# Last mixture of experts: split down weights stationary, 512 activation columns moving

## The chip, the cores and the metric

The program runs on one NeuronCore of one Trainium2 chip. Its engines are TensorE (PE, with its weight loads as PEld), VectorE (DVE), ScalarE (ACT), GpSimd (POOL) and SyncE (SP, which here only issues DMAs). The metric is the device time of one execution in microseconds; the number to predict is the median over runs of the changed kernel.

## What is computed

A two-layer language-model tower on 2048 tokens of width 128: token features, attention, a mixture of experts, a second attention with a latent path, and last the block that the change is in:

```python
y = o.transpose(0, 2, 1, 3).reshape(b, n, d) @ Wo
gate = jax.nn.softmax(y @ gate_W + gate_b, axis=-1)
hid = jax.nn.gelu(jnp.einsum('bnd,edf->bnef', y, W1) + b1)
eo = jnp.einsum('bnef,efd->bned', hid, W2) + b2
out = jnp.einsum('bned,bne->bnd', eo, gate)
```

There are 8 experts with 512 hidden features each, all are computed for every token, weighted by the softmax gate and summed; the result is added to the residual `h`. Everything is float32.

## The kernel before

The program is written by hand, one instruction stream per engine; an engine waits for counts of semaphores (`wait_ge`), and the order on each engine is the order of the code. Tokens lie in `NB` = 16 blocks of 128; the last stage works on `NG` = 4 groups of `GB` = 4 blocks, 512 tokens. `E2` = 8 experts, `NC2` = 4 chunks of 128 hidden features. An *expert step* below is one expert of one group; there are 32. All streams unroll group 0; the other groups are a hardware loop (`Fori`), on TensorE without the last group, which is unrolled again.

The up projection (`up`, L1511) holds the weights stationary and moves 512 token columns. Its operands are split: fp32r is a float32 whose low bits are dropped for a faster matmul, so a factor is kept as a high part (rounded to fp32r) and a low part (what is left), and three products high x high, low x high and high x low are summed in PSUM, one bank for each chunk `f`. The down projection (`down`, L1521) is the other way round: the activations are stationary, four blocks of 128 tokens, and the weights move, in plain f32:

```python
for u in range(GB):
    for f in range(NC2):
        last = pe.matmul(bank[4 + e % 2][:, u * P:(u + 1) * P], hidf[:, e % 2, f, u * P:(u + 1) * P], w2f[:, e, f, :],
                         start=(f == 0), stop=(f == NC2 - 1))
```

So tokens end on partitions, and the gate of a token is a scalar per partition. ScalarE turns each up bank into `hidf` by a gelu with bias (`hiddenf`, L706). VectorE (`experts2`, L1099) multiplies each block by its gate column and adds it to `acc`, four operations per step:

```python
for u in range(GB):
    b = GB * grp + u
    last = dve.scalar_tensor_tensor(acc[:, u, :], bank[4 + e % 2][:, u * P:(u + 1) * P], g2[:, b, e:e + 1],
                                    h[:, b, :] if e == 0 else acc[:, u, :], ALU.mult, ALU.add)
```

TensorE's order is up(0, 0), and then in every step the up block of the next expert and the down block of this one. So ScalarE has a whole down block for its gelus, and the two PSUM banks 4 and 5 alternate between experts. In the first two steps of group 0 the gates are also transposed (`weights_transposed`, L1532, eight transposes for each half of the blocks), copied by ScalarE to `g2T` (L718), multiplied with the expert biases (`second_biases`, L1540) and added to `h` by VectorE (L1105). SP stores `acc` after each group (`store`, L356). GpSimd has no work in this stage. The weights `w1f` and `w2f` arrive much earlier.

## Time and profile before

| | |
|---|---|
| median of 3 runs | 829.61 us (828.52 to 829.72) |
| profiled execution, from the first to the last instruction (span) | 824.0 us |
| the same execution's whole time | not listed; 829.61 - 824.0 = 5.6 us lie outside the span if it was like the median |
| busy TensorE / weight loads | 695.3 / 586.2 us |
| busy VectorE / ScalarE / GpSimd | 463.1 / 382.1 / 204.4 us |

Times are counted from the start of the span. Matmuls are pipelined, so their durations overlap: how long a block of them takes is read from start to start. A group's row shows line, engine, operation, output and inputs, shapes and count, then the busy time and the mean of one in ns, then the idle time of the engine just before and what ended it. A name that ends in `_r` or a type `fp32r` is the fp32r view of a tile. `arena` and `big` are two large buffers from which most tiles of this stage are cut.

### The profile page before, as it was taken

To read this page: it belongs to the slowest core of one execution; us is meant where nothing else is said; L and a number is where in the kernel's file an instruction comes from. 1 tells how busy PE (TensorE), PEld (TensorE's weight loads), DVE (VectorE), ACT (ScalarE), POOL (GpSimd) and SP (SyncE) were. 2 spreads that over 40 slices of the span, in tenths; PEclk is the share of its full clock that TensorE was granted. 3 is DMA by queue.
4 is the path that set the end of the run, shared out by engine and by line. 5 is a ranking of instruction groups with operands and counts; after the bars stand their busy time and mean duration, and the time that the engine had idled before them with its cause. 6 is when DMAs were issued, how large, how long until landed. Compare 5 with 4: busy or idle time off the path is not lost.

```text
span 824.0 us, 14828 instructions
## 1 busy us (share of the span) xinstructions
PE 695.3 (84%) x4762; PEld 586.2 (71%) x4762; DVE 463.1 (56%) x1165; ACT 382.1 (46%) x1159; POOL 204.4 (25%) x321
## 2 busy tenths in 40 slices
PE   2779789999979677518999988688889999999997
PEld 1449678888867576416777777445569999999997
DVE  5746556666635699965899997367732111121112
ACT  2257444545426476513554444156653344344432
POOL 1221001010113466645344331167710000000000
PEclk9999999999968799859999999569979999999999
DMA  6000232323140000000000000000000000000000
GB/s 209 20 1 0 84 112 97 125 83 118 60 193 1 1 0 1 0 0 1 1 1 0 1 0 0 1 2 0 0 1 2 1 14 1 1 13 0 14 1 14
DMA packets 21459, 24.18 MB, mean 29 GB/s; under 512 B 3757, under 2 KB 18216, under 8 KB 21160
## 3 DMA queue, kind: packets, MB, share of 16 engines
q1 hardware_dynamic: 21416, 23.62, 8.3%
q8 instruction: 25, 0.41, 0.2%
q14 instruction: 18, 0.15, 0.1%
HBM read 8.94 MB, written 1.05 MB: 12 GB/s over the span
## 4 chain that ended last, share of the span: by engine, by line
PE 48%; DVE 25%; issue 12%; ACT 7%; POOL 6%; DVEq 1%; DMA 1%; SPq 0%; POOLq 0%; ACTq 0%
PE psum L1528 14%; ACT arena L559 4%; PE psum L1181 4%; PE psum L1517 4%; PE psum L1518 4%; PE psum L1519 4%; DVE arena L941 3%; PE psum L1209 3%; DVE arena L998 2%; DVE big L936 2%; PE psum L1359 2%; DVE big L1015 2%; PE psum L1374 1%; PE psum L1214 1%; PE psum L1225 1%
## 5 line engine op out<-in xcount | busy, mean ns | idle before, releaser
L712 ACT ACTIVATE big<-psum,b1f 128x512 f32<-128x512 f32 x128 | 86.6, 688 | 106.9 <-PE psum L1519 106.8
L1528 PEld LDWEIGHTS psum<-big 128*128 128x128 f32 x1024 | 118.9, 192 | 2.5
L1528 PE MATMUL psum<-big 128*128 128x128 f32 x1024 | 119.5, 275 | 0.0
L1114 DVE SCALAR_TENSOR_TENSOR arena<-psum,arena 128x128 f32<-128x128 f32 x112 | 31.6, 345 | 138.9 <-PE psum L1528 138.9
L380 POOL TENSOR_TENSOR var_eps<-mv,eps 128x1 f32<-128x1 f32 x32 | 6.1, 190 | 193.1 <-DVE mv L778 193.1
L1517 PE MATMUL psum<-xT_all_r,big_r 128*128 (+1 forms) x128 | 53.4, 417 | 0.3 <-DVE arena L1070 0.3
L597 ACT ACTIVATE big<-big 128x128 f32<-128x128 f32 x128 | 37.7, 295 | 28.1 <-DVE big L936 28.1
L1518 PE MATMUL psum<-xT_all_r,big_r 128*128 (+1 forms) x128 | 50.7, 396 | 0.0
L1519 PE MATMUL psum<-wm_r,big_r 128*128 (+1 forms) x128 | 50.6, 396 | 0.0
L559 ACT ACTIVATE arena<-psum,arena 128x128 f32<-128x128 f32 x128 | 44.9, 379 | 9.2 <-DVE arena L859 8.7
L1374 PEld LDWEIGHTS psum<-big 128*128 128x128 f32 x256 | 34.7, 200 | 15.3 <-issue 14.6
L1309 PE MATMUL psum<-xT_all,wm 128*128 128x256 f32 (+1 forms) x128 | 35.0, 422 | 10.3 <-ACT big L588 9.9
L1209 PE MATMUL psum<-ident,arena 128*128 128x128 f32 x256 | 35.2, 294 | 10.1 <-ACT arena L559 6.4
L1359 PE MATMUL psum<-big,arena 128*128 128x512 f32 (+1 forms) x96 | 42.9, 530 | 0.0
L429 POOL TENSOR_TENSOR big<-big,gamma 128x1024 f32<-128x1024 f32 x16 | 37.7, 2357 | 19.6 <-DVE big L936 19.6
L1209 PEld LDWEIGHTS psum<-ident,arena 128*128 128x128 f32 x256 | 32.3, 205 | 14.2 <-issue 8.4
L785 DVE TENSOR_SCALAR xhat<-h,mv,rstd 128x128 f32 (+1 forms) x48 | 21.4, 445 | 34.5 <-POOL rstd L382 22.0
L1138 PE MATMUL psum<-ident,xhat 128*128 128x128 f32 x48 | 14.7, 307 | 30.4 <-DVE xhat L785 30.4
L551 ACT ACTIVATE arena<-psum 128x512 f32<-128x512 f32 x16 | 9.5, 596 | 63.2 <-PE psum L1225 63.2
L1309 PEld LDWEIGHTS psum<-xT_all,wm 128*128 128x128 f32 x128 | 25.2, 209 | 16.4 <-ACT big L588 6.6
L1318 PEld LDWEIGHTS psum<-wm,big 128*128 128x128 f32 x256 | 33.9, 207 | 3.8 <-ACT big L588 2.8
L1318 PE MATMUL psum<-wm,big 128*128 128x128 f32 x256 | 33.8, 290 | 2.6 <-ACT big L588 2.6
(270 smaller groups left out, 1671.0 us busy)
## 6 DMA issues: line engine op xcount, KB each, us to landing
arena<-big SPq DMA_DIRECT2D x16, 512.0 KB, 3.2
arena<-big SPq DMA_DIRECT2D x16, 256.0 KB, 2.7
big<-w1f_dram SPq DMA_DIRECT2D x1, 2048.0 KB
big<-w2f_dram SPq DMA_DIRECT2D x1, 2048.0 KB
arena<-xT_all SPq DMA_DIRECT2D x16, 64.0 KB, 1.8
out_dram<-arena SPq DMA_DIRECT2D x4, 256.0 KB, 2.3
wkv<-L_attn_Wkv_dram SPq DMA_DIRECT2D x1, 512.0 KB, 4.8
wm<-w1m_dram SPq DMA_DIRECT2D x1, 512.0 KB
```

Of the source, the lines that this page charges most:

```text
L429: pool.tensor_tensor(yg[:, u], ym[:, u], gamma[:], ALU.mult).then_inc(g["yg"], 1)
L559: e = act.activation(probs[:, v, odd, tile, :], bank[2 + odd][:, tile * P:(tile + 1) * P], ACT.Exp, bias=negmax[:, v, odd, tile:tile + 1], ...
L712: act.activation(hidf[:, e % 2, f, :], bank[f], ACT.Gelu_apprx_tanh, bias=b1f[:, e, f:f + 1]).then_inc(g["hf"], 1)
L1209: pe.matmul(bank[2 + odd][:, tile * P:(tile + 1) * P], posTs[:, v, 2 * tile + odd, :], ident[:], start=(tile == 0), stop=False, skip_group ...
L1309: last = pe.matmul(bank[pair % 2][:, e % 2 * 2 * P:(e % 2 + 1) * 2 * P], w1m[:, e, :], xT_all[:, bass.ds(2 * t, 2), :], start=True, stop=True)
L1318: last = pe.matmul(bank[2 + 2 * half + e // 4][:, e % 4 * P:(e % 4 + 1) * P], hid[:, 1 - u, e, half * P:(half + 1) * P], w2m[:, e, :], sta ...
L1359: last = pe.matmul(dst, queries[:, u, :], keys.rearrange("p h r -> p (h r)"), start=False, stop=True, skip_group_check=True)
L1374: pe.matmul(bank[5][:, hd * (D1 + 1):(hd + 1) * (D1 + 1)], pT1[:, u, hd * P:(hd + 1) * P], v1[:, b, hd, :], start=True, stop=True)
L1517: pe.matmul(bank[f], w1f_hi[:, cols], y_hi[:, span, :], start=True, stop=False)
L1518: pe.matmul(bank[f], w1f_lo[:, cols], y_hi[:, span, :], start=False, stop=False)
L1519: pe.matmul(bank[f], w1f_hi[:, cols], y_lo[:, span, :], start=False, stop=True).then_inc(g["hf_psum"], 1)
L1528: last = pe.matmul(bank[4 + e % 2][:, u * P:(u + 1) * P], hidf[:, e % 2, f, u * P:(u + 1) * P], w2f[:, e, f, :], start=(f == 0), stop=(f = ...
```

## The change

The down projection gets the form of the up projection. `w2f` is split per expert: ScalarE writes the high part `w2f_hi` (`second_weights`), GpSimd the low part. The gelu writes a single f32 buffer `hidf`; its high part `hid_hi` is made by VectorE for chunks 0 and 2 and by ScalarE for chunks 1 and 3, its low part `hid_lo` by VectorE (`halves`). `down` is twelve matmuls with the weights stationary and 512 tokens moving, so its result has features on partitions and tokens on columns. The gate of a token is then a value per column: SP writes `g2T` to a DRAM buffer and reads, for each step, one expert's 512 gates back to all 128 partitions (`gate_rows`, four slots). VectorE multiplies the PSUM bank by that and adds it to `accT` (`weigh`, one step late: after the halves of the next expert). After a group, TensorE transposes `accT` back (`back`, after the next group's second up block) and VectorE adds `h` (`finish`). The bias matmuls move from steps 0 and 1 to steps 2 and 3. The next gelu of a chunk waits for the low part of the chunk before it (`hid_lo`), since `hidf` is single.

The diff without the renamed semaphores of earlier stages (several one-shot semaphores there are merged into counters with the same waits):

```diff
+        hidf = arena[:, 4096:6144].rearrange("p (f n) -> p f n", f=NC2)
+        accT = arena[:, 6144:6656]
+        weighted = arena[:, 6656:7168]
+        gate_rows = arena[:, 7168:9216].rearrange("p (s n) -> p s n", s=GB)
...
-        hidf = big[:, 0:4096].rearrange("p (v f n) -> p v f n", v=2, f=NC2)
+        w2f_hi = split[:, 0:4096].rearrange("p (e f n) -> p e f n", e=E2, f=NC2)
+        w2f_lo = split[:, 20480:24576].rearrange("p (e f n) -> p e f n", e=E2, f=NC2)
+        hid_hi = split[:, 4096:8192].rearrange("p (v f n) -> p v f n", v=2, f=NC2)
+        hid_lo = split[:, 16384:20480].rearrange("p (v f n) -> p v f n", v=2, f=NC2)
+        gates_dram = nc.dram_tensor("gates_by_expert", (E2, NB * P), F32, kind="Internal").ap()
...
+                sp.wait_ge(g["g2T"], 2)
+                sp.dma_start(gates_dram, g2T).then_inc(g["ld_moe1"], 16)
+                sp.wait_ge(g["ld_moe1"], 80)
+
                 def store(grp):
                     sp.wait_ge(g["out_acc"], grp + 1)
-                    sp.dma_start(out[bass.ds(GB * grp, GB)].rearrange("b p n -> p b n"), acc[:]).then_inc(g["stored"], 16)
-                store(0)
-                with sp.Fori(1, NG) as grp:
-                    store(grp)
+                    sp.dma_start(out[GB * grp:GB * grp + GB].rearrange("b p n -> p b n"), acc[:]).then_inc(g["stored"], 16)
+                for grp in range(NG):
+                    for e in range(E2):
+                        n = E2 * grp + e
+                        if n >= 4:
+                            sp.wait_ge(g["weighted"], n - 3)
+                        sp.dma_start(gate_rows[:, e % 4, :], gates_dram[e, GB * P * grp:GB * P * (grp + 1)].partition_broadcast(P)).then_inc(g[f"gate_in{e % 4}"], 16)
+                        if grp > 0 and e == 5:
+                            store(grp - 1)
+                store(NG - 1)
...
+                for e in range(E2):
+                    pool.wait_ge(g["w_hi"], NB + e + 1)
+                    pool.tensor_tensor(w2f_lo[:, e], w2f[:, e], f32(w2f_hi[:, e]), ALU.subtract).then_inc(g["w_lo"], 1)
...
+                def second_weights(e):
+                    act.activation(w2f_hi[:, e], w2f[:, e], ACT.Copy).then_inc(g["w_hi"], 1)
+
                 def hiddenf(grp, e):
+                    n = E2 * grp + e
                     for f in range(NC2):
-                        n = NC2 * (E2 * grp + e) + f
-                        act.wait_ge(g["hf_psum"], n + 1)
-                        if f == 0 and (e >= 2 or later(grp, 1)):
-                            act.wait_ge(g["eo_psum"], E2 * grp + e - 1)
-                        act.activation(hidf[:, e % 2, f, :], bank[f], ACT.Gelu_apprx_tanh, bias=b1f[:, e, f:f + 1]).then_inc(g["hf"], 1)
-
+                        act.wait_ge(g["hf_psum"], NC2 * n + f + 1)
+                        if e > 0 or later(grp, 1):
+                            act.wait_ge(g["hid_lo"], NC2 * n - NC2 + f + 1)
+                        act.activation(hidf[:, f, :], bank[f], ACT.Gelu_apprx_tanh, bias=b1f[:, e, f:f + 1]).then_inc(g["hf"], 1)
+                        if f % 2 == 1:
+                            act.wait_ge(g["hf"], NC2 * n + f + 1)
+                            if f == 1 and (e >= 2 or later(grp, 1)):
+                                act.wait_ge(g["eo_psum"], n - 1)
+                            act.activation(hid_hi[:, e % 2, f, :], hidf[:, f, :], ACT.Copy).then_inc(g["hid_hi_act"], 1)
+
+                second_weights(0)
                 for e in range(E2):
                     hiddenf(0, e)
                     if e < 2:
                         act.wait_ge(g["g2T_psum"], e + 1)
                         act.activation(g2T[:, 8 * P * e:8 * P * (e + 1)].rearrange("p (a n) -> p a n", a=2), psum[0:E2, 6:8, :],
                                        ACT.Copy).then_inc(g["g2T"], 1)
+                    if e + 1 < E2:
+                        second_weights(e + 1)
...
+                def halves(grp, e):
+                    n = E2 * grp + e
+                    if e >= 2 or later(grp, 1):
+                        dve.wait_ge(g["eo_psum"], n - 1)
+                    for f in range(NC2):
+                        if f % 2 == 0:
+                            dve.wait_ge(g["hf"], NC2 * n + f + 1)
+                            dve.tensor_copy(hid_hi[:, e % 2, f, :], hidf[:, f, :]).then_inc(g["hid_hi_dve"], 1)
+                            dve.wait_ge(g["hid_hi_dve"], 2 * n + f // 2 + 1)
+                        else:
+                            dve.wait_ge(g["hid_hi_act"], 2 * n + f // 2 + 1)
+                        dve.tensor_tensor(hid_lo[:, e % 2, f, :], hidf[:, f, :], f32(hid_hi[:, e % 2, f, :]), ALU.subtract).then_inc(g["hid_lo"], 1)
+
+                def weigh(grp, e):
+                    n = E2 * grp + e
+                    dve.wait_ge(g["eo_psum"], n + 1)
+                    dve.wait_ge(g[f"gate_in{e % 4}"], 32 * grp + 16 * (e // 4) + 16)
+                    if e == 0 and later(grp, 1):
+                        dve.wait_ge(g["accT_psum"], grp)
+                    if e > 1 or (e == 1 and later(grp, 1)):
+                        dve.wait_ge(g["acc"], (E2 - 1) * grp + e - 1)
+                    dve.tensor_tensor(accT if e == 0 else weighted, bank[4 + e % 2], gate_rows[:, e % 4, :], ALU.mult).then_inc(g["weighted"], 1)
+                    if e > 0:
+                        dve.wait_ge(g["weighted"], n + 1)
+                        dve.tensor_tensor(accT, accT, weighted, ALU.add).then_inc(g["acc"], 1)
+
+                def finish(grp):
+                    dve.wait_ge(g["accT_psum"], grp + 1)
+                    if later(grp, 1):
+                        dve.wait_ge(g["stored"], 16 * grp)
+                    dve.tensor_tensor(acc, h[:, bass.ds(GB * grp, GB), :], bank[6].rearrange("p (b n) -> p b n", b=GB), ALU.add).then_inc(g["out_acc"], 1)
+
+                def add_second_biases(part):
+                    rows = h[:, 8 * part:8 * part + 8, :]
+                    dve.wait_ge(g["b2_psum"], part + 1)
+                    dve.tensor_tensor(rows, rows, psum[:, 6:8, :].rearrange("p a (b n) -> p (a b) n", n=P), ALU.add).then_inc(g["h_b2"], 1)
+
+                for e in range(E2):
+                    halves(0, e)
+                    if e > 0:
+                        weigh(0, e - 1)
+                    if e in (2, 3):
+                        add_second_biases(e - 2)
+                with dve.Fori(1, NG) as grp:
                     for e in range(E2):
...
+                        halves(grp, e)
+                        if e == 1:
+                            finish(grp - 1)
                         if e > 0:
...
+                            weigh(grp, e - 1)
+                        else:
+                            weigh(grp - 1, E2 - 1)
+                weigh(NG - 1, E2 - 1)
+                finish(NG - 1)
...
                 def down(grp, e):
                     n = E2 * grp + e
-                    pe.wait_ge(g["hf"], NC2 * n + NC2)
+                    pe.wait_ge(g["hid_lo"], NC2 * n + NC2)
+                    if isinstance(grp, int) and grp == 0:
+                        pe.wait_ge(g["w_lo"], NB + e + 1)
                     if e >= 2 or later(grp, 1):
-                        pe.wait_ge(g["acc"], n - 1)
-                    for u in range(GB):
-                        for f in range(NC2):
-                            last = pe.matmul(bank[4 + e % 2][:, u * P:(u + 1) * P], hidf[:, e % 2, f, u * P:(u + 1) * P], w2f[:, e, f, :],
-                                             start=(f == 0), stop=(f == NC2 - 1))
+                        pe.wait_ge(g["weighted"], n - 1)
+                    dst = bank[4 + e % 2]
+                    for f in range(NC2):
+                        pe.matmul(dst, w2f_hi[:, e, f, :], hid_hi[:, e % 2, f, :], start=(f == 0), stop=False)
+                        pe.matmul(dst, w2f_lo[:, e, f, :], hid_hi[:, e % 2, f, :], start=False, stop=False)
+                        last = pe.matmul(dst, w2f_hi[:, e, f, :], hid_lo[:, e % 2, f, :], start=False, stop=(f == NC2 - 1))
                     last.then_inc(g["eo_psum"], 1)
...
                 def second_biases(part):
-                    pe.wait_ge(g["g2T"], part + 1)
+                    pe.wait_ge(g["g2T"], 2)
+                    if part:
+                        pe.wait_ge(g["h_b2"], part)
...
+                def back(grp):
+                    pe.wait_ge(g["acc"], (E2 - 1) * grp + E2 - 1)
+                    if later(grp, 1):
+                        pe.wait_ge(g["out_acc"], grp)
+                    else:
+                        pe.wait_ge(g["h_b2"], 2)
+                    for b in range(GB):
+                        last = pe.transpose(bank[6][:, b * P:(b + 1) * P], accT[:, b * P:(b + 1) * P], ident[:])
+                    last.then_inc(g["accT_psum"], 1)
+                up(0, 0)
+                for e in range(E2):
+                    if e < 2:
+                        weights_transposed(e)
+                    up((e + 1) // E2, (e + 1) % E2)
+                    if e in (2, 3):
+                        second_biases(e - 2)
+                    down(0, e)
+                with pe.Fori(1, NG - 1) as grp:
                     for e in range(E2):
...
+                        up(grp + (e + 1) // E2, (e + 1) % E2)
+                        if e == 0:
+                            back(grp - 1)
                         down(grp, e)
...
+                for e in range(E2):
+                    if e + 1 < E2:
+                        up(NG - 1, e + 1)
+                    if e == 0:
+                        back(NG - 2)
+                    down(NG - 1, e)
+                back(NG - 1)
```

On TensorE, in step 4 of group 0: what each kernel has behind the up block of expert 5 (`big` holds `hidf` and `w2f` before; `big_r` is its fp32r view, here `w2f_hi`, `w2f_lo`, `hid_hi`, `hid_lo`). Before:

```order
L1528 MATMUL psum<-big 128x128 [waits acc,hf]
L1528 MATMUL psum<-big 128x128 x15
L1517 MATMUL psum<-xT_all_r,big_r 128x512 [waits hf]
L1518 MATMUL psum<-xT_all_r,big_r 128x512
L1519 MATMUL psum<-wm_r,big_r 128x512
```

And after the change:

```order
L1591 MATMUL psum<-big_r 128x512 [waits weighted,w_lo,hid_lo]
L1592 MATMUL psum<-big_r 128x512
L1593 MATMUL psum<-big_r 128x512
L1591 MATMUL psum<-big_r 128x512
L1592 MATMUL psum<-big_r 128x512
L1593 MATMUL psum<-big_r 128x512
L1591 MATMUL psum<-big_r 128x512
L1592 MATMUL psum<-big_r 128x512
L1593 MATMUL psum<-big_r 128x512
L1591 MATMUL psum<-big_r 128x512
L1592 MATMUL psum<-big_r 128x512
L1593 MATMUL psum<-big_r 128x512
```

Sixteen matmuls of 128 columns became twelve of 512, and the block waits for VectorE's low parts (`hid_lo`) and GpSimd's (`w_lo`) where it waited for the gelu (`hf`).

On VectorE, in group 0: before, one expert's turn (here expert 2) is

```order
L1114 SCALAR_TENSOR_TENSOR arena<-psum,arena 128x128 [waits acc,eo_psum]
L1114 SCALAR_TENSOR_TENSOR arena<-psum,arena 128x128 x3
```

and after the change, from the first use of a gate row (expert 0) over the halves of expert 2 to the weighing of expert 1:

```order
L1150 TENSOR_TENSOR arena<-psum,arena 128x512 [waits gate_in0,eo_psum]
L1136 CAST big_r<-arena 128x512 [waits hf,eo_psum]
L1140 TENSOR_TENSOR big_r<-arena,big_r 128x512 [waits hid_hi_dve]
L1140 TENSOR_TENSOR big_r<-arena,big_r 128x512 [waits hid_hi_act]
L1136 CAST big_r<-arena 128x512 [waits hf]
L1140 TENSOR_TENSOR big_r<-arena,big_r 128x512 [waits hid_hi_dve]
L1140 TENSOR_TENSOR big_r<-arena,big_r 128x512 [waits hid_hi_act]
L1150 TENSOR_TENSOR arena<-psum,arena 128x512 [waits gate_in1,eo_psum]
L1153 TENSOR_TENSOR arena<-arena 128x512 [waits weighted]
```

Four operations of 128 columns became eight of 512, and the casts and subtractions of expert 2 now stand behind the wait for the first gate row (`gate_in0`).

## Rows read from the trace of the kernel before

**Rows 1.** The page: span, busy time of each engine, chain by engine.

```profile
span 824.0 us, 14828 instructions
...
PE 695.3 (84%) x4762; PEld 586.2 (71%) x4762; DVE 463.1 (56%) x1165; ACT 382.1 (46%) x1159; POOL 204.4 (25%) x321
...
PE 48%; DVE 25%; issue 12%; ACT 7%; POOL 6%; DVEq 1%; DMA 1%; SPq 0%; POOLq 0%; ACTq 0%
```

**Rows 2.** Windows: busy us (count) of each engine, granted TensorE clock, DMA share, GB/s.

```profile
609.70:613.60 3.90, 3.89 (x9) 3.12 (x10) 1.31 (x5) 2.97 (x4) 0.00 (x0) 0.50 0.00 0
...
640.00:821.00 181.00, 179.79 (x1263) 166.23 (x1261) 33.41 (x120) 76.12 (x112) 0.00 (x0) 1.00 0.02 5
```

**Rows 3.** Timeline, one expert step: start us, duration us, engine, line, operation.

```profile
702.46 0.48 PE L1517 MATMUL psum<-xT_all_r,big_r 128*128 x1
...
702.77 0.40 PE L1518 MATMUL psum<-xT_all_r,big_r 128*128 x1
...
705.28 3.73 PE L1528 MATMUL psum<-big 128*128 128x128 f32 x32
...
708.76 0.48 PE L1517 MATMUL psum<-xT_all_r,big_r 128*128 x1
```

**Rows 4.** The page, costliest groups: ScalarE and VectorE in the stage.

```profile
L712 ACT ACTIVATE big<-psum,b1f 128x512 f32<-128x512 f32 x128 | 86.6, 688 | 106.9 <-PE psum L1519 106.8
...
L1114 DVE SCALAR_TENSOR_TENSOR arena<-psum,arena 128x128 f32<-128x128 f32 x112 | 31.6, 345 | 138.9 <-PE psum L1528 138.9
```

**Rows 5.** Timeline, TensorE near the start of the stage.

```profile
614.44 1.04 PE L1537 MATMUL psum<-ident,arena 128*8 128x128 f32 x8
...
620.14 3.84 PE L1528 MATMUL psum<-big 128*128 128x128 f32 x32
```

**Rows 6.** Timeline, the end of the program.

```profile
812.49 7.30 PE L1528 MATMUL psum<-big 128*128 128x128 f32 x64
...
819.94 1.13 DVE L1114 SCALAR_TENSOR_TENSOR arena<-psum,arena 128x128 f32<-128x128 f32 x4 [2.45 <-PE psum L1528]
821.30 0.37 SPq L358 DMA_DIRECT2D out_dram<-arena  x1
```

**Rows 7.** Timeline, VectorE: operations 512 wide on SBUF.

```profile
23.48 0.69 DVE L820 TENSOR_TENSOR h<-h,arena 128x512 f32<-128x512 f32 x1
24.21 0.69 DVE L822 TENSOR_TENSOR h<-h,arena 128x512 f32<-128x512 f32 x1
...
61.05 0.60 DVE L834 COPY arena<-big 64x512 f32<-64x512 f32 x1
```

**Rows 8.** Groups by shape, ScalarE: a copy of 256 columns into fp32r.

```profile
L701 ACT ACTIVATE big_r<-big 128x256 fp32r<-128x256 f32 x8 | 3.3, 409 | 2.0 <-DVE h L1024 2.0
```

**Rows 9.** Timeline, VectorE: two operations, the second not dependent on the first.

```profile
303.20 1.22 DVE L952 TENSOR_TENSOR big<-big,ycoef 128x1024 f32<-128x1024 f32 x1
304.34 0.16 DVE L930 TENSOR_SCALAR yvar<-ysum 128x8 f32<-128x8 f32 x1
```

**Rows 10.** Timeline, VectorE: one-input and two-input operation, 128 wide, SBUF.

```profile
3.90 0.21 DVE L736 TENSOR_SCALAR arena<-dur 16x128 f32<-16x128 f32 x1 [3.90 <-DMA dur<-fside_BS_durations_dram]
...
5.49 0.28 DVE L743 TENSOR_TENSOR arena<-arena 16x128 f32<-16x128 f32 x1
```

**Rows 11.** Groups by shape, GpSimd: 256 wide, f32 result and fp32r result.

```profile
L448 POOL TENSOR_TENSOR big<-arena,rows 128x256 f32<-128x256 f32 x16 | 9.8, 611 | 0.0
...
L493 POOL TENSOR_TENSOR big_r<-big,big_r 128x256 fp32r<-128x256 f32 x8 | 5.8, 726 | 0.0
```

**Rows 12.** Instructions of one line, VectorE L943: ns min/median/max.

```profile
L943 DVE TENSOR_TENSOR h<-h,arena x16: 293/1072/1199, 270.9 to 360.6; 128x128 f32 x12, 128x128 f32<-128x128 f32 x4
```

**Rows 13.** DMA issues: KB each, median us from issue to landing.

```profile
arena<-xT_all SPq DMA_DIRECT2D x16, 64.0 KB, 1.8
out_dram<-arena SPq DMA_DIRECT2D x4, 256.0 KB, 2.3
...
bo<-L_attn_bo_dram SPq DMA_DIRECT2D x2, 64.0 KB, 4.8
```

More of the change, by code:

```diff
@@ L911, in _ @@
                 link(dve.tensor_tensor(top[:, 1], top[:, 1], over(tops[:, 4, :]), ALU.mult))
[L912 removed]
+                dve.tensor_tensor(gates[:], top[:, 0], top[:, 1], ALU.add).then_inc(g["moe0_dve"], 1)
                 dve.wait_ge(g["ld_att1"], 240)
                 link(dve.tensor_scalar(nbg1[:], nbg1[:], -1.0, None, ALU.mult))
[L917 removed]
+                dve.tensor_scalar(qbias[:], b1a[:, 0:3:2], float(D1) ** -0.5, None, ALU.mult).then_inc(g["moe0_dve"], 1)
                 def add_betas(part):
@@ L1126, in _ @@
                 pe.wait_ge(g["ld_const"], 96)
-                pe.matmul(bank[1][0:NF, 0:P], tab_l[:], tab_r[:], start=True, stop=True).then_inc(g["table_psum"], 1)
-                pe.wait_ge(g["trig"], 1)
-                pe.wait_ge(g["val_ready"], 1)
+                pe.matmul(bank[1][0:NF, 0:P], tab_l[:], tab_r[:], start=True, stop=True).then_inc(g["tok_pe"], 1)
+                pe.wait_ge(g["tok_act"], 2)
+                pe.wait_ge(g["tok_dve"], 3)
                 for f in range(6):
                     last = pe.transpose(bank[0][:, f * NB:(f + 1) * NB], val[:, f, :], ident[0:NB, 0:NB])
-                last.then_inc(g["valT_psum"], 1)
-                pe.wait_ge(g["table_ready"], 1)
+                last.then_inc(g["tok_pe"], 1)
+                pe.wait_ge(g["tok_act"], 3)
                 pe.wait_ge(g["ld_att0"], 80)
@@ L1534, in weights_transposed @@
                     if part:
-                        pe.wait_ge(g["h_b2"], part)
+                        pe.wait_ge(g["g2T"], part)
                     for b in range(8):
```

88 lines of the change are left out of this document (24 added, 64 removed), and 2 rows, old and new, of the table g2T.

## Prediction

> **What bounds the kernel now.** I read the page first [rows 1]: over the whole span of 824.0 us TensorE is busy 84% and VectorE 56%, but that is an average over stages with different limits. So next the windows [rows 2]. The stage that the change touches begins with the first up matmul at 609.7 us and lasts to the end. From 640 to 821 us TensorE is busy 179.8 of 181.0 us at a granted clock of 1.00 (2.4 GHz); VectorE works 33.4 us of it, ScalarE 76.1, GpSimd nothing. Only the first 3.9 us ran at 0.50 (1.2 GHz). The third view is the timeline of one expert step [rows 3]: twelve up matmuls from 702.46 to 705.28 (2.82 us), then 32 records of the down projection (16 matmuls, each recorded twice) until the next step's first up matmul at 708.76 (3.48 us). One step is 6.30 us, there are 4 x 8 = 32, and no gap lies between them. The groups of the other two engines say the same from their side [rows 4]: ScalarE idled 106.8 us for the up matmuls, VectorE 138.9 us for the down matmuls. So this stage is paced by TensorE's issue, and about 4.9 us of every 6.3 on VectorE are free. Whatever shortens TensorE's step is worth its full length until another engine's step is the longest.
>
> **The change, part by part.**
>
> *Down projection on TensorE.* 16 two-record f32 matmuls go, 12 split ones of 128x512 come: the shape, type and 512 moving columns of the up matmuls. Those follow each other at (705.28 - 702.77)/11 = 0.228 us [rows 3]. A step becomes 24 x 0.228 = 5.47 us instead of 6.30: 0.83 saved (0.74 in the down part, 0.09 because the first up matmul after the f32 records took 0.31). 32 steps: **-26.6 us**.
>
> *Transposes back.* Four 128-column f32 transposes per group. Eight of the gates' transposes took 1.04 us with the last one's end, so four take 0.45 (bounds 0.4 to 0.6) [rows 5]. Three of the four groups have them inside the stream, after the next group's second up block; by then VectorE has the sum (below), so no wait: **+1.4 us**. The gates' transposes and the bias matmuls stay 32 in number and only move.
>
> *The end.* Now VectorE starts 0.15 us after the last matmul (812.49 + 7.30 = 819.79) and needs 1.13 us to 821.07; the store follows [rows 6]. Afterwards: multiply 0.69 and a gap of 0.04, add 0.69, four transposes with hand-overs 0.8, the add of h 0.69 (durations from [rows 7]): 2.9 against 1.13, **+1.8 us**. The store itself is the same.
>
> *ScalarE.* Per step four gelus of 0.688 [rows 4] and two copies of 512 columns to fp32r. A 256-wide one took 0.409 [rows 8], so at most 0.82 each: 2.75 + 1.64 = 4.4 us, in group 0 with the weights' copy 5.2. All are under 5.47 and behind TensorE: zero. If that cover went (a TensorE step under 4.4), ScalarE would be next. The copy of expert 0's weights comes before the first gelu and delays it by up to 0.8; the second up block ends some 4 us later, so that is covered too.
>
> *VectorE.* This is the part I worked on longest. Per step it gets two casts, four subtractions, one multiply from PSUM, one add, all 512 wide, and loses four operations of 1.13 us in sum. A two-input operation of 512 takes 0.69, a dependent one starts 0.73 after the one before [rows 7]; where nothing is waited for, the next starts 0.08 before the end (1.14 for 1.22) [rows 9], so 0.61. The cast to fp32r is in no row. At 128 wide a one-input operation took 0.21, a two-input one 0.28 [rows 10]; with (0.69 - 0.28)/384 = 1.07 ns an element, the 0.07 is 64 elements, so one-input work runs at two elements per cycle and a 512 cast is 0.21 + 384 x 0.53 ns = 0.42 (estimate from these rows). The nearest copy of 512, a strided one, took 0.60 [rows 7]. I take 0.42 because the casts here are contiguous, like the 128-wide row; upper end 0.69. The step: casts 2 x 0.46, subtractions 4 x 0.61, multiply 0.73, add 0.61 = **4.70 us**; with all eight at 0.73, 5.84. At 4.70 it hides under 5.47 with 0.77 to spare.
> The Trainium skill, VectorE: DVE Perf Modes, section on the perf-mode tier table, gives fp32 SBUF copies two elements per cycle and tensor-tensor one; [rows 10] agree, and the 0.60 of [rows 7] does not. By the rule the sum stays as it is, by the 0.60 the step is 5.06, still hidden.
>
> *GpSimd.* It subtracts eight times in group 0. It took 0.611 us for 256 columns in f32 and 0.726 into fp32r [rows 11], so 1.45 at most for 512; each is due a whole step later, so the subtractions themselves cost nothing. But they meet VectorE: L943, 128 wide, took 0.29 at best and 1.07 at the median in a stage where GpSimd works beside it [rows 12]. 0.78 lost per meeting, one meeting per step, against 0.77 to spare: I take **+0.5 us**, bounds 0 and 4 (second rival).
>
> *The gates' way through DRAM.* SP waits for both halves of g2T, writes 64 KB, waits, then reads 256 KB rows. VectorE's first multiply waits for the first read, and behind it in VectorE's queue stand the casts and subtractions of step 2, which down(0, 2) waits for. Without a stall: the first down of the old kernel began at 620.14 with 2 us of bias matmuls ahead of it [rows 5]; these move to steps 2 and 3, so down(0, 0) starts near 618, the second gate transposes end near 621.7, ScalarE has copied them near 622.7. A 64 KB move inside the chip landed in 1.8 us, a 256 KB store in 2.3, a broadcast while the queue was full in 4.8 [rows 13]. Write and read: 627 to 632. Then multiply 0.7 and casts and subtractions 3.4: 631 to 636. TensorE arrives at down(0, 2) near 632 (up, down, up and the biases from 621.7). I take the lower end with **+0.5 us** (nothing else uses the queues then [rows 2]); bounds 0 and 4. Later slots are asked for four steps (22 us) ahead: zero.
>
> *Sum.* -26.6 + 1.4 + 1.8 + 0.5 + 0.5 = -22.4 us on the span of 824.0. The page gives only the span of its execution; the median of the runs is 829.61, 5.6 us of it outside the span and untouched. 829.61 - 22.4 = 807.2, rounded to 807.
>
> **The rivals.** Less than 0.2% (1.7 us) is about what a measurement here cannot tell from no change.
> - *VectorE paces the steps* (0.13). If every one of its eight operations costs 0.73, its step is 5.84, 0.37 over TensorE's: 32 x 0.37 = 11.8, so 819. For it: every operation now waits for a semaphore, and no row casts to fp32r. Against: [rows 9, 10], and half of the waits are for things long done.
> - *GpSimd holds VectorE for the whole of each subtraction* (0.05). 1.45 per step in group 0 makes 6.15 against 5.47, with the two bias steps absorbing it: 6 x 0.68 = 4, so 811. For it: the 1.2 us maximum of [rows 12]. Against: its median leaves only 0.78. The Trainium skill, SBUF — State Buffer, section Who interferes with whom, calls the port pair these engines share an exclusive lock held for the whole instruction; [rows 12] fit that, since a lock met halfway costs half.
> - *Slower: VectorE's fp32r results are slow* (0.04). Place: the four subtractions of each step. The losses of the sum (4.2 us) are 0.13 per step, so from 6.30 - 0.13 = 6.17 us per VectorE step there is nothing gained, and from 6.22 it is a measurable loss; that is (6.22 - 4.70)/4 = 0.38 more on each subtraction, 0.99 instead of 0.61. At twice the time per element (0.55 more) the step is 6.9 and the time 829.6 + 32 x (6.9 - 6.17) = 853. For it: GpSimd pays 19% for fp32r [rows 11], VectorE never writes it in this trace. Against: 19% would give a step of 5.2, still hidden, and ScalarE writes it without trouble.
>
> **How the numbers follow.** TensorE paces: 0.76, at 807 (805 to 811 by the small bounds). VectorE paces 0.13, lock 0.05, slower 0.04, and 0.02 for a VectorE step that lands near 6.17. Faster 0.76 + 0.13 + 0.05 = 0.94, same 0.02, slower 0.04. The range goes from 803 (no stall at all, and matmuls a shade closer) to 819, the price of the first rival.
>
> **What would show it.** In the changed profile: down matmuls of 128x512 every 0.23 us and a step of 5.4 to 5.5 us between the first up matmuls; VectorE busy some 4.7 of it with casts near 0.42 and subtractions near 0.69; idle time of VectorE and ScalarE still ended by TensorE; one stall of TensorE, at most a few us, at the third down block; some 6 us from the last down matmul to the end instead of 4.2. I am wrong if TensorE's idle time inside the steps is ended by VectorE, if the casts take 0.6 or more together with dependent gaps everywhere, or if the granted clock leaves 1.00 in the stage.

## The result, and the profile after

The changed kernel took 804.95 us in the median (804.17 to 806.57) beside 829.66 us before (828.52 to 830.21): a ratio of 0.9707, interval 0.9686 to 0.9728. In a second set, five runs gave 806.52 beside 827.67, ratio 0.9737 (0.9713 to 0.9761). The prediction was 807.0, range 803 to 819. The profiled execution took 804.17 us with a span of 802.4. So 1.8 us lie outside the span, not 5.6, and before it is the same (a later run: 827.67 with a span of 825.9).

The page, which answers to [rows 1]: span, busy time, and the groups that the prediction costed (busy us, mean ns | idle time before, releaser).

```profile
span 802.4 us, 13939 instructions
...
PE 672.1 (84%) x4138; PEld 546.2 (68%) x4138; DVE 585.3 (73%) x1293; ACT 420.9 (52%) x1231; POOL 215.5 (27%) x329
...
L734 ACT ACTIVATE arena<-psum,b1f 128x512 f32<-128x512 f32 x128 | 83.5, 682 | 51.6 <-PE psum L1580 48.0
L1140 DVE TENSOR_TENSOR big_r<-arena,big_r 128x512 fp32r<-128x512 f32 x128 | 88.9, 706 | 8.0 <-ACT big_r L739 4.2
...
L1591 PE MATMUL psum<-big_r 128*128 128x512 f32 x128 | 51.0, 399 | 1.3 <-DVE big_r L1140 1.3
...
L739 ACT ACTIVATE big_r<-arena 128x512 fp32r<-128x512 f32 x64 | 40.5, 633 | 2.3
```

Read it as [rows 4] were read. ScalarE's gelus still idle for TensorE (48.0 us), but less than half as long as before, since ScalarE copies too. VectorE's share of the span went from 56 to 73%. Before its 32 down blocks TensorE waited for VectorE 1.3 us in all.

The windows, which answer to [rows 2] (busy us and count of PE, PEld, DVE, ACT, POOL; granted clock; DMA share; GB/s):

```profile
609.70:613.60 3.90, 3.90 (x10) 3.07 (x10) 2.89 (x6) 3.62 (x6) 1.27 (x1) 0.50 0.00 0
633.00:637.10 4.10, 4.06 (x12) 3.21 (x13) 4.03 (x5) 2.08 (x4) 1.28 (x1) 0.63 0.45 122
...
665.00:760.00 95.00, 95.00 (x426) 78.67 (x425) 84.80 (x141) 65.92 (x105) 0.00 (x0) 1.00 0.19 56
760.00:796.00 36.00, 36.00 (x159) 29.48 (x158) 31.16 (x51) 22.77 (x36) 0.00 (x0) 1.00 0.12 37
```

From 665 us on TensorE has no gap and the full clock. The second row is a surprise: a second stretch at half clock (1.2 GHz), which the kernel before does not have (there the granted clock is 1.00 in every window from 618 us on).

The timeline of one step of TensorE, which answers to [rows 3]: first and second up matmul, first down matmul, next step's first up matmul.

```profile
645.17 0.39 PE L1578 MATMUL psum<-xT_all_r,big_r 128*128 128x512 f32 x1
645.40 0.39 PE L1579 MATMUL psum<-xT_all_r,big_r 128*128 128x512 f32 x1
...
647.89 0.39 PE L1591 MATMUL psum<-big_r 128*128 128x512 f32 x1
...
650.61 0.39 PE L1578 MATMUL psum<-xT_all_r,big_r 128*128 128x512 f32 x1
```

24 matmuls in 5.44 us, 0.2267 each: 2.72 up, 2.72 down. The steps that contain the transposes back are 5.93 or 5.94.

The timeline of the opening, VectorE and TensorE, at the first use of a gate row:

```profile
628.97 0.69 DVE L1150 TENSOR_TENSOR arena<-psum,arena 128x512 f32<-128x512 f32 x1 [7.11 <-DMA arena<-gates_by_expert]
...
629.68 2.05 PE L1610 MATMUL psum<-b2f,arena 8*128 8x128 f32 x16
633.04 0.50 PE L1591 MATMUL psum<-big_r 128*128 128x512 f32 x1 [1.31 <-DVE big_r L1140]
...
635.35 0.63 PE L1592 MATMUL psum<-big_r 128*128 128x512 f32 x1
635.78 0.63 PE L1593 MATMUL psum<-big_r 128*128 128x512 f32 x1
```

VectorE idles 7.11 us for the gate row; the casts and subtractions of expert 2 queue behind it; TensorE, through with its bias matmuls, waits 1.31 us, and shortly after it its matmuls come every 0.43 us instead of 0.2267.

The end, which answers to [rows 6]:

```profile
796.37 0.39 PE L1593 MATMUL psum<-big_r 128*128 128x512 f32 x1
796.80 0.69 DVE L1150 TENSOR_TENSOR arena<-psum,arena 128x512 f32<-128x512 f32 x1 [1.50 <-PE psum L1593]
797.52 0.69 DVE L1153 TENSOR_TENSOR arena<-arena 128x512 f32<-128x512 f32 x1
798.27 0.66 PE L1620 MATMUL psum<-ident,arena 128*128 128x128 f32 x4 [1.51 <-DVE arena L1153]
798.96 0.69 DVE L1159 TENSOR_TENSOR arena<-h,psum 128x512 f32<-128x512 f32 x1 [0.75 <-PE psum L1620]
799.68 0.39 SPq L368 DMA_DIRECT2D out_dram<-arena  x1
```

### The profile page after: what moved, and what is told of

Read it like the earlier page. It is cut to its first block, busy times and chain, and to the rows that moved or that the text cites. A ratio compares the mean times of both kernels' runs of the same rounds, so it can differ in the third digit from the quotient of the medians.

```text
span 802.4 us, 13939 instructions
## 1 busy us (share of the span) xinstructions
PE 672.1 (84%) x4138; PEld 546.2 (68%) x4138; DVE 585.3 (73%) x1293; ACT 420.9 (52%) x1231; POOL 215.5 (27%) x329
## 4 chain that ended last, share of the span: by engine, by line
PE 46%; DVE 23%; issue 12%; POOL 8%; ACT 7%; DMA 1%; DVEq 1%; SPq 0%; POOLq 0%; ACTq 0%
ACT arena L578 4%; PE psum L1242 4%; PE psum L1591 4%; PE psum L1592 4%; PE psum L1593 4%; PE psum L1578 4%; PE psum L1580 3%; PE psum L1579 3%; PE psum L1270 3%; DVE arena L1028 2%; POOL big L445 2%; DVE arena L971 2%; PE psum L1420 2%; DVE big L1045 2%; PE psum L1370 2%
## 5 line engine op out<-in xcount | busy, mean ns | idle before, releaser
L734 ACT ACTIVATE arena<-psum,b1f 128x512 f32<-128x512 f32 x128 | 83.5, 682 | 51.6 <-PE psum L1580 48.0
L1140 DVE TENSOR_TENSOR big_r<-arena,big_r 128x512 fp32r<-128x512 f32 x128 | 88.9, 706 | 8.0 <-ACT big_r L739 4.2
L1591 PE MATMUL psum<-big_r 128*128 128x512 f32 x128 | 51.0, 399 | 1.3 <-DVE big_r L1140 1.3
L1578 PE MATMUL psum<-xT_all_r,big_r 128*128 (+1 forms) x128 | 51.0, 398 | 0.4 <-DVE arena L1100 0.4
L1592 PE MATMUL psum<-big_r 128*128 128x512 f32 x128 | 50.6, 395 | 0.0
L1579 PE MATMUL psum<-xT_all_r,big_r 128*128 (+1 forms) x128 | 50.6, 395 | 0.0
L1593 PE MATMUL psum<-big_r 128*128 128x512 f32 x128 | 50.5, 395 | 0.0
L1435 PEld LDWEIGHTS psum<-big 128*128 128x128 f32 x256 | 34.7, 200 | 15.3 <-issue 14.6
L739 ACT ACTIVATE big_r<-arena 128x512 fp32r<-128x512 f32 x64 | 40.5, 633 | 2.3
```

What stands on the lines that cost most here:

```text
L734: act.activation(hidf[:, f, :], bank[f], ACT.Gelu_apprx_tanh, bias=b1f[:, e, f:f + 1]).then_inc(g["hf"], 1)
L1140: dve.tensor_tensor(hid_lo[:, e % 2, f, :], hidf[:, f, :], f32(hid_hi[:, e % 2, f, :]), ALU.subtract).then_inc(g["hid_lo"], 1)
L1578: pe.matmul(bank[f], w1f_hi[:, cols], y_hi[:, span, :], start=True, stop=False)
L1579: pe.matmul(bank[f], w1f_lo[:, cols], y_hi[:, span, :], start=False, stop=False)
L1591: pe.matmul(dst, w2f_hi[:, e, f, :], hid_hi[:, e % 2, f, :], start=(f == 0), stop=False)
L1592: pe.matmul(dst, w2f_lo[:, e, f, :], hid_hi[:, e % 2, f, :], start=False, stop=False)
```

## The experiments

A step is again one expert of one group; the opening is the stretch from the stage's first up matmul to the one of its sixth step. The theory: TensorE paces, at 24 x 0.2267 us a step; VectorE comes next; the gate rows' way costs a wait and a stretch of half clock. The rivals: VectorE paces; the gain comes from the orientation, or from the split, alone; the half clock has nothing to do with the wait. The changed kernel itself ran beside the first of them.

> The changed kernel once more, to have its time and profile beside those of the other runs of this set: 804 to 806 us. Nothing to tell apart, except whether the half clock from 633.8 to 637.1 us is there in another execution too: if it follows from the 1.3 us in which TensorE waits at the third down block, it comes again; if it was a chance of the one execution, it does not.

806.52 us, span 804.8. TensorE waited 1.51 us at the same place. The half clock came again, but from about 643.7 to 647, 8 us after the wait and right behind the second block of bias matmuls (lines of 8x128):

```profile
635.52 0.50 PE L1591 MATMUL psum<-big_r 128*128 128x512 f32 x1 [1.51 <-DVE big_r L1140]
...
641.19 2.05 PE L1610 MATMUL psum<-b2f,arena 8*128 8x128 f32 x16
643.16 0.50 PE L1591 MATMUL psum<-big_r 128*128 128x512 f32 x1
...
644.44 0.63 PE L1592 MATMUL psum<-big_r 128*128 128x512 f32 x1
```

So the wait may not be what lowers it; two runs below ask that.

### Split or orientation

Two runs make a table of four with the kernels before and after. The old orientation with split operands (of the diff, the first of three products; the gates, the bias blocks and the end go back to their old form with it):

```diff
-                    for f in range(NC2):
-                        pe.matmul(dst, w2f_hi[:, e, f, :], hid_hi[:, e % 2, f, :], start=(f == 0), stop=False)
...
+                    for u in range(GB):
+                        cols = slice(u * P, (u + 1) * P)
+                        dst = bank[4 + e % 2][:, cols]
+                        for f in range(NC2):
+                            pe.matmul(dst, hid_hi[:, e % 2, f, cols], w2f_hi[:, e, f, :], start=(f == 0), stop=False)
...
```

> The operands stay split in two, but the down projection keeps its old orientation: the activations' blocks of 128 tokens are stationary and the 128 weight columns move, 48 matmuls of 128x128 per step instead of 12 of 128x512; the gates multiply as scalars per token while adding, as before, so that no gate rows go through DRAM and nothing is transposed back. Theory (the split pays only with long moving operands): each costs about what one of the two records of an old f32 matmul cost, 3.48/32 = 0.109 us, so 48 x 0.109 = 5.2 us and a step of 7.9; 2.5 x 32 = 79 us more than the changed kernel, less some 5 us for the stall, the transposes and the shorter end: 880 us. Rival (the split alone makes the gain, and the orientation nothing): a matmul costs by its columns, 0.2267/4 = 0.057 us, the step stays at 5.44 and the time is 800 us.

And the new orientation without the split products:

```diff
-                        pe.matmul(dst, w2f_hi[:, e, f, :], hid_hi[:, e % 2, f, :], start=(f == 0), stop=False)
-                        pe.matmul(dst, w2f_lo[:, e, f, :], hid_hi[:, e % 2, f, :], start=False, stop=False)
-                        last = pe.matmul(dst, w2f_hi[:, e, f, :], hid_lo[:, e % 2, f, :], start=False, stop=(f == NC2 - 1))
+                        last = pe.matmul(dst, f32(w2f_hi[:, e, f, :]), f32(hid_hi[:, e % 2, f, :]), start=(f == 0), stop=(f == NC2 - 1))
```

> The new orientation without the split products: four f32 matmuls of 128x512 per down block, from the high parts alone (the products with the low parts are left out; all work of the other engines stays). Theory (an f32 matmul costs as many cycles a column at 512 as at 128, 3.48/4 = 0.87 us for 512 columns, and the gain is that of 3 products for 4 passes): 3.48 us per down block as before the change, a step of 6.2, 0.76 x 32 = 24 us more than the changed kernel: 829 us. Rival (the 512 moving columns make the gain by themselves): a down block of 2.7 us or less, 805 us or below.

| down projection | 128 columns move | 512 columns move |
|---|---|---|
| f32 | before: ratio 1, step 6.30 us | 828.51 us, ratio 1.0022 (1.0007 to 1.0038), step 6.17 us |
| split fp32r | 895.57 us, ratio 1.0832 (1.0802 to 1.0861), step 8.14 us | changed: ratio 0.9707, step 5.44 us |

The timeline of the split operands in the old orientation, and then that of f32 in the new one:

```profile
700.54 0.28 PE L1578 MATMUL psum<-big_r 128*128 128x128 f32 x1
700.65 0.27 PE L1579 MATMUL psum<-big_r 128*128 128x128 f32 x1
700.76 0.28 PE L1580 MATMUL psum<-big_r 128*128 128x128 f32 x1
```

```profile
700.98 3.59 PE L1591 MATMUL psum<-big_r 128*128 128x512 f32 x8
704.01 0.79 PE L1578 MATMUL psum<-xT_all_r,big_r 128*128 x1
```

An fp32r matmul costs 0.11 us at 128 columns and 0.2267 at 512: four of the narrow ones cost twice one wide one. In f32 the width hardly matters: the step is 6.17 us instead of 6.30 (the up matmul at 704.01 starts under the last of the eight f32 records, so the block is read from the step), and the 0.13 us of the step, 4 us in all, goes into the gate rows, the transposes and the end. So neither half of the change gains by itself (the split +8.3%, the width nothing); together they make the 2.9%. The theory's 829 was right to 0.5 us; the 880 was 16 too low, since each of the 48 narrow matmuls takes 0.113 us instead of 0.109 (8.14 instead of 7.9 a step) and 13 us of its opening ran at half clock.

### How far VectorE is behind

The casts moved to ScalarE, or all of them to VectorE (in the first, VectorE's `tensor_copy` goes and ScalarE copies every chunk; in the second, the reverse; the diffs are cut to the lines that show it):

```diff
-                        if f % 2 == 1:
-                            act.wait_ge(g["hf"], NC2 * n + f + 1)
...
+                        act.wait_ge(g["hf"], NC2 * n + f + 1)
...
```

> ScalarE makes all four high parts of a step, VectorE none. Theory (TensorE paces with 24 x 0.2267 = 5.44 us a step): VectorE falls from some 4.8 to 3.9 busy us per step, ScalarE rises to 4 x 0.68 + 4 x 0.63 = 5.24, both under 5.44, so nothing is gained; in group 0, where ScalarE also copies weights (0.61), its step is 5.85 and up to 0.4 x 6 = 2.4 us can be lost: 805 to 807.5. Rival (VectorE paces, or is near enough to hold TensorE up again and again): with 0.9 us less on VectorE the time falls, by 3 us or more.

810.98 us: a miss, 4.5 above the changed kernel's 806.52 beside it. The steady steps are 5.44 as expected, and relieving VectorE gains nothing, so the rival falls. The spans (808.0 beside 804.8) differ by 1.8 us in the opening, 0.3 in the three steps with the transposes back (6.03 instead of 5.93), and 1.2 at the end. The opening did not lose by the copies' own time: TensorE waits there once, for the gate row. ScalarE also copies the gates on their way to DRAM, and the second of those copies, which the write to DRAM waits for, now ended at 625.94, 15.0 us after the stage's first matmul; in the changed kernel the write was issued after 13.3 (622.69). The gate row was used at 632.44, TensorE waited 1.95 us, and two stretches of half clock followed. The 1.2 us are a wait before the very last down block, which has no up block in front of it:

```profile
799.36 0.50 PE L1585 MATMUL psum<-big_r 128*128 128x512 f32 x1 [1.21 <-DVE big_r L1134]
...
802.02 0.39 PE L1587 MATMUL psum<-big_r 128*128 128x512 f32 x1
```

The changed kernel does not wait there.

The second, all casts on VectorE:

```diff
-                        if f % 2 == 0:
-                            dve.wait_ge(g["hf"], NC2 * n + f + 1)
-                            dve.tensor_copy(hid_hi[:, e % 2, f, :], hidf[:, f, :]).then_inc(g["hid_hi_dve"], 1)
...
+                        dve.wait_ge(g["hf"], NC2 * n + f + 1)
+                        dve.tensor_copy(hid_hi[:, e % 2, f, :], hidf[:, f, :]).then_inc(g["hid_hi_dve"], 1)
...
```

> VectorE makes all four high parts of a step, ScalarE none. Theory (VectorE is busy 140.31 us in 158, that is 4.83 of each 5.44, and comes next after TensorE): two more casts of 0.453 make 5.74 us, 0.30 over TensorE's step, so 0.30 x 31 = 9 us are lost: 813 to 817 us, and TensorE's idle time inside the steps is ended by VectorE. Rival (VectorE's busy time holds waiting that would shrink, so that its true step is far under 4.8): no change, 805.

812.36 us: just under the range, and for another reason. TensorE does not wait in most steps, which are 5.44 still; it waits where a group ends (6.45 instead of 5.94), and most is lost in group 0, beside GpSimd (steps of 6.52 and 7.28 instead of 5.50 and 5.93) and at the gate row (11.64 + 9.24 instead of 10.61 + 7.69). Before the last down block it waits 1.57 us.

> The product of the weights' low part with the activations' high part is left out: 8 matmuls per down block instead of 12. TensorE's step falls to 20 x 0.2267 = 4.53 us. Theory (VectorE, busy 4.83 us a step, is next): the step becomes 4.83 to 4.95, 0.49 to 0.61 x 32 = 16 to 20 us go, 785 to 789, with TensorE waiting for VectorE in most steps. Rival 1 (VectorE is further away than its busy time says, TensorE still paces): 0.907 x 32 = 29 us go, 776. Rival 2 (the matmuls are not what paces the steps now): less than 5 us go.

```diff
-                        pe.matmul(dst, w2f_lo[:, e, f, :], hid_hi[:, e % 2, f, :], start=False, stop=False)
```

784.61 us, 0.4 below the theory's range. But TensorE does not wait in most steps, as that expected: outside group 0 they are 20 x 0.2267 = 4.53 us, and only those with the transposes back are longer, 5.46 and 5.48 (6.38 behind group 0); before the last down block it waits 1.53 us. VectorE's timeline tells why:

```profile
683.30 1.29 DVE L1140 TENSOR_TENSOR big_r<-arena,big_r 128x512 fp32r<-128x512 f32 x2
684.51 0.42 DVE L1136 CAST big_r<-arena 128x512 fp32r<-128x512 f32 x1
684.96 1.29 DVE L1140 TENSOR_TENSOR big_r<-arena,big_r 128x512 fp32r<-128x512 f32 x2
686.17 0.68 DVE L1150 TENSOR_TENSOR arena<-psum,arena 128x512 f32<-128x512 f32 x1
686.89 0.69 DVE L1153 TENSOR_TENSOR arena<-arena 128x512 f32<-128x512 f32 x1
687.50 0.42 DVE L1136 CAST big_r<-arena 128x512 fp32r<-128x512 f32 x1
687.96 1.29 DVE L1140 TENSOR_TENSOR big_r<-arena,big_r 128x512 fp32r<-128x512 f32 x2
```

Added from start to start, two casts (0.45), two pairs of subtractions (1.21), a multiply (0.72) and an add (0.61) are 4.65 us. Eight of these are 37.2 us, and that is the group of this kernel, from the end of one long step to the end of the next (671.40 to 708.61, 37.21); a group's first step has no add, but the add of `h` stands in its place. VectorE paces; it falls 0.12 behind in each step, the double buffers hide that, and the whole debt is asked for where the transposes back need the finished sum. In the run with ten operations the same sum is 4.65 + 2 x 0.45 = 5.55, a group 44.4 us, and 44.53 was measured; TensorE alone would need 44.0. So VectorE's true step is 4.65 us, 0.79 under TensorE's; the 4.83 that I had divided out of the busy time was too high, because records of operations with a gap behind them do not overlap and those back to back do.

### The gate rows, the clock and the end

VectorE's first multiply by a gate row moves behind the casts and subtractions of expert 2:

```diff
-                    if e > 0:
+                    if e == 2:
+                        weigh(0, 0)
+                    if e > 1:
                         weigh(0, e - 1)
```

> VectorE's first multiply by a gate row is moved behind the casts and subtractions of expert 2, so these no longer stand behind the gates' way through DRAM. Theory (the stall of 1.31 us and the 12 matmuls at half clock that follow, 3.3 us for 1.65, are one cost and hang on the gate rows): TensorE does not wait at the third down block, the clock stays at 1.00, and 3.0 us go: 802 us. Rival 1 (the clock falls because of the 32 bias matmuls of 8 rows or of something else there, not because of the wait): only 1.3 us go, 803.6. Rival 2 (expert 2's casts are late for another reason, such as GpSimd's subtractions beside them): nothing goes, 805.

803.45 us (799.21 to 805.69), 3.1 below the changed kernel beside it. Its TensorE does not wait, and the clock stays up:

```profile
631.75 2.05 PE L1612 MATMUL psum<-b2f,arena 8*128 8x128 f32 x16
633.72 0.50 PE L1593 MATMUL psum<-big_r 128*128 128x512 f32 x1
634.06 0.40 PE L1594 MATMUL psum<-big_r 128*128 128x512 f32 x1
```

The opening, from the first up matmul to the sixth step's, is 32.75 us instead of 35.79: 3.04 us, the theory's number. (The changed kernel's second execution took 36.60; of those 3.85 us 0.67 lie in the first step, where the half clock at the stage's start lasted longer.) The medians alone, whose runs scatter by some us, would not carry it; these two stretches do.

Whether waiting lowers the clock, or the matmuls of 8 rows beside it, two more runs took apart. In the first, the bias blocks and VectorE's adds of them move two steps on (TensorE's part is shown); in the second, on top of the later gate row, each is issued three times:

```diff
-                    if e in (2, 3):
-                        second_biases(e - 2)
+                    if e in (4, 5):
+                        second_biases(e - 4)
```

> The changed kernel, with the two blocks of bias matmuls (8 rows) moved from steps 2 and 3 to steps 4 and 5, so that the wait at the third down block is longer (1.3 + 2.05 = 3.4 us) and has no bias matmuls ahead of it. Theory (the wait lowers the clock): a stretch of half clock of some 3.3 us follows the wait, and steps 4 and 5 are 5.44 + 2.2 = 7.64 us without one; the time is 2.05 us more than the changed kernel's, since the wait no longer has the biases under it: 807 to 808.5. Rival (the blocks of bias matmuls lower it): no half clock behind the wait, but one at the blocks in steps 4 and 5.

```diff
-                    for b in range(8):
+                    for b in [*range(8), *range(8), *range(8)]:
```

> The kernel with the later gate row, with each block of bias matmuls issued three times over (the same result written again), so that TensorE works on matmuls of 8 rows for 6.2 us in one piece, twice, without waiting. Theory (the wait lowers the clock, these matmuls do not): the clock stays at 1.00, and the two steps are 4.1 us longer each: 803.45 + 8.2 = 811.7 us. Rival (matmuls that use few rows lower the clock as waiting does): a half clock in or right behind the blocks, with 1.6 us or more for each: 814 us and up.

806.47 us (0.5 under the range, the wait being 3.06 and not 3.4) and 815.48. Both come from a set in which the kernel before had 830.17, beside 827.67 in the set of 803.45, so the stretches carry the reading: the two steps with the tripled blocks took 14.37 and 14.44 us, 7.65 and 7.64 with single ones. TensorE's timeline of the first, then of the second:

```profile
633.11 0.50 PE L1591 MATMUL psum<-big_r 128*128 128x512 f32 x1 [3.06 <-DVE big_r L1140]
...
634.99 0.63 PE L1591 MATMUL psum<-big_r 128*128 128x512 f32 x1
...
645.85 2.05 PE L1610 MATMUL psum<-b2f,arena 8*128 8x128 f32 x16
647.82 0.50 PE L1591 MATMUL psum<-big_r 128*128 128x512 f32 x1
648.16 0.40 PE L1592 MATMUL psum<-big_r 128*128 128x512 f32 x1
```

```profile
630.48 6.54 PE L1612 MATMUL psum<-b2f,arena 8*128 8x128 f32 x48
636.95 0.80 PE L1593 MATMUL psum<-big_r 128*128 128x512 f32 x1
637.54 0.63 PE L1594 MATMUL psum<-big_r 128*128 128x512 f32 x1
```

Both theory and rival hold. A wait of 3.06 us with no bias matmul ahead brings the half clock, and the two bias blocks of 2.05 us later in that run do not (granted clock 1.00 from 644 to 660 us). But 6.5 and 7.2 us of them in one piece, without a gap, bring it too.

A single block of 2.05 us is less regular. In six profiles a block is followed by a wait of 0.51 to 2.38 us (the changed kernel twice, the casts on ScalarE or on VectorE, two products, wide f32): the half clock came within 1 us of the wait in five of them. Of the sixteen blocks with no wait in the 5 us before or behind them, four were followed by it: the second ones in the changed kernel's second execution and in the two runs with the casts moved, and the first one in the old orientation. And a wait of 1.21 to 1.57 us with no block near, before the last down block of three runs above, left the clock up for the 1.9 to 2.9 us that the block took. So a short wait right behind a block mostly lowers the clock, and neither is sure to do it alone; with the later gate row there is no wait, and the clock stayed up in both kernels that have it with single blocks. What decides in the single case is not shown.

Last, the later gate row together with an end in two halves of 256 columns (down matmuls, multiply, add, transposes, last add and store of the last step):

```diff
...
+                for s in range(2):
+                    pe.wait_ge(g["weighted"], E2 * NG - 2 + s)
+                    cols = slice(2 * P * s, 2 * P * s + 2 * P)
+                    dst = bank[5 - s][:, 0:2 * P]
...
```

> As the kernel with the later gate row, and the last expert's down projection, multiply, add, transposes, last add and store are done in two halves of 256 columns, so that the first half's work lies under the second half's matmuls. Theory (the end is a chain in which each step waits for the one before, 2.92 us from the last matmul's end at 796.76 to the store at 799.68): with 256 columns multiply, add and last add take 0.42 each instead of 0.69, the two transposes some 0.5 with their hand-over: 1.9 us instead of 2.9, so 1.0 us below the kernel with the later gate row, 801 if that one is at 802. Rival (what counts is the store and its landing, some 2.7 us whatever came before, and two stores get into each other's way): no gain, 0 to +1.

802.05 us (800.44 to 804.36), ratio to before 0.9692 (0.9668 to 0.9717), span 799.2. The end in its timeline:

```profile
794.80 0.29 PE L1668 MATMUL psum<-big_r 128*128 128x256 f32 x1
...
795.12 0.42 DVE L1191 TENSOR_TENSOR arena<-psum,arena 128x256 f32<-128x256 f32 x1 [0.56 <-PE psum L1668]
...
796.54 0.42 DVE L1197 TENSOR_TENSOR arena<-h,psum 128x256 f32<-128x256 f32 x1 [0.20 <-PE psum L1674]
```

From the last down matmul's start to the end of the last add it is 2.16 us, where the changed kernel took 3.28 (796.37 to 799.65): the 1.1 us expected. Against the run with the later gate row alone the medians, 802.05 and 803.45, agree with that but overlap in their runs; it is faster than the changed kernel beside it (806.52).

## Why the prediction was right

The forecast's mechanism, its sign and its size held. Term by term, on the spans (802.4 - 824.0 = -21.6, predicted -22.4):

- *Down projection on TensorE*, -26.6 predicted. The step is 5.44 instead of 5.47: 32 x 0.866 = -27.7. The 0.228 was read in an up block whose first matmuls, behind f32 ones, come 0.23 apart; a step without f32 matmuls keeps 0.2267 throughout. That cost 1.1 us.
- *Transposes back*, +1.4. Three steps are 5.93 instead of 5.44: +1.5, without a wait.
- *The end*, +1.8. From VectorE's start to the end of its last add it is 2.85 us (796.80 to 799.65), for the forecast's 2.9; with a shorter hand-over from TensorE (0.04 for 0.15) the end came to +1.5 or +1.6.
- *GpSimd and gates in group 0*, 0.5 each. Together they cost 3.3 (GpSimd's own part, one step of 5.50 after the opening, adds 0.06): the opening of five steps shrank by 0.2 us (35.99 to 35.79) where four shorter down blocks should have given 3.5. This is the term that was mis-sized. The step "I take the lower end with +0.5 us" held for the landing (the row was in use at 628.97, inside "627 to 632") but took the 0.5 for the wait, which was 1.31 with all its casts behind, and left out the stretch of half clock behind it (1.65 us). With the multiply moved, both are gone, and 803.45 was measured, beside the 803 that the range gave for no stall.
- The sum of the terms as measured: -27.7 + 1.5 + 1.5 + 3.3 = -21.4; the stage began 0.3 us earlier than before (609.38 for 609.71), which makes -21.7 for the -21.6 measured. That the forecast's -22.4 came so near is in part luck: 1.1 us too little on the down projection offset half of the 2.3 too little on the gate rows. The medians beside each other give 24.7 us in the first set and 21.2 in the second.
- *A sign of being wrong that came*: "if the granted clock leaves 1.00 in the stage". It did, at 633.84. It cost 1.65 us and did not touch what paces the other steps, so the forecast stood; but the forecast had no term for it.
- *VectorE*: 4.70 us forecast, 4.65 measured; casts 0.42, the estimate to the hundredth. The strided 0.60 was rightly not taken. By the Trainium skill, VectorE: DVE Perf Modes, the perf-mode tier table, an fp32 copy in SBUF runs two elements per cycle; the 0.42 here agrees, for a result in fp32r, beside 0.69 for two inputs.
- *The step that was wrong in form*: "5.6 us of it outside the span and untouched". It is 1.8. The profiled execution of before took some 824.0 + 1.8 = 825.8 us, less than the 828.52 to 829.72 of the runs listed beside it, so that the sum against its own time, 825.8 - 22.4 = 803.4, would have been 0.8 too low, and the 807.2 was 2.3 too high against the median of 804.95. The range covered both.

Of the rivals, VectorE pacing did not come: it would with two more casts or four matmuls fewer. GpSimd did hold VectorE, and it was hidden by a hair. In the two steps where GpSimd subtracts beside a pair of subtractions, the pair took 2.26 us instead of 1.29, so VectorE's step was 4.65 + 0.97 = 5.62, and TensorE's next step was 5.50 once instead of 5.44 (in the second execution the loss fell partly on GpSimd, 1.84 us for one subtraction, and no step was longer); where TensorE's step is 4.53, the same steps became 5.75 and 5.77. The Trainium skill, SBUF — State Buffer, Who interferes with whom, calls the pair of ports that these two engines share an exclusive lock; GpSimd's operation took 1.27 to 1.56 us, and a loss of 0.97 on the pair it met fits that. The slower rival fell: fp32r results cost VectorE nothing, 0.69 as in [rows 7].

## What to carry to other kernels

Split operands and a wide moving operand belong together: in these runs a narrow fp32r matmul cost twice its share of a wide one, so that the split alone lost 8.3% and the width alone gained nothing. Judge an engine's reserve by adding starts of back-to-back operations, not by dividing its busy time, and look for its debt where buffers are exchanged (the group's end), not in the steps. And put no first use of a long DMA path at the head of an in-order queue: the price here was not the wait of 1.31 us alone, but 1.65 us of half clock behind it.

## What was not expected of the hardware

The granted clock fell to 0.50 behind a wait of 1.31 us that followed 2 us of 8-row matmuls, and in 6.5 us of such matmuls with no wait at all, where the profile calls TensorE busy throughout. Matmuls of the same type and 128 columns with all 128 rows did not lower it: before the change they fill over half of every step at 1.00 [rows 2]. The windows of the run with the bias blocks three times over, TensorE alone (busy us and count, granted clock, DMA share, GB/s):

```profile
633.00:637.00 4.00, 4.00 (x29) 0.75 0.87 160
637.00:641.00 4.00, 4.00 (x11) 0.50 0.01 2
```

The Trainium skill, TensorE: Matmul & The Clock Gate, What's actually happening, has the clock follow how busy TensorE was lately. The wait of 3.06 us agrees; the rows above, without a wait, are not told by that sentence. The run in the old orientation fell to half clock right behind one bias block of 2.05 us, with narrow matmuls after it and no wait, and kept it for 13 us; why there and not in the kernel before, with the same blocks, stays open, as it does for the second block of the changed kernel: in one execution the clock fell some 0.6 us behind it, in the other it stayed up. No run here tells those apart.
